# Layer 2 rewritten: row transforms kept on chip, first product with still weights, output product in small units

## The chip, the cores and the metric

One core of a Trainium2 chip runs the whole program in one launch. The metric is the device time of a run in microseconds (us). All data is fp32.

## What is computed

The input is 4 images of 192 channels, 256 x 256. Each of two layers first normalises its input over 32 groups of channels and adds its result to what it was given (this follows from the kernel and the lines of the reference below, cut to what matters).

```python
# layer 1: a 1x1 product over channels, then a filter on the spectrum of each 8x8 patch
y = jnp.einsum('oc,bchw->bohw', w_proj, x)
yp = jnp.fft.irfft2(jnp.fft.rfft2(patches_8x8(y)) * fft_filter)
# layer 2
x1 = _c1x1(x, conv1_w)                                # 192 -> 48 channels
x_0, x_05, x_1 = x1[:, :16], x1[:, 16:32], x1[:, 32:48]
Fre = _frft2d(x_05.astype(C64), 0.5)                  # fractional Fourier transform
mag, pha = jnp.abs(Fre), jnp.angle(Fre)
mag_out = _c1x1(_c3x3(mag * mask1, mag_s_w, mag_s_b) * mask1
                + _c1x1(mag * mask2, mag_f_w, mag_f_b) * mask2, mag_w, mag_b)
pha_out = _c1x1(pha, pha_w, pha_b)
ifrft = jnp.abs(_frft2d(polar(mag_out, pha_out), -0.5))
fre = jnp.fft.rfft2(x_1)
mo = _c1x1(jnp.abs(fre), conv_1_w, conv_1_b)
po = _c1x1(jnp.angle(fre), conv_1_w, conv_1_b)
x_1o = jnp.fft.irfft2(polar(mo, po))
x_0o = _c1x1(x_0, conv_0_w, conv_0_b)
return _c1x1(jnp.concatenate([x_0o, ifrft, x_1o], axis=1), conv2_w)   # 48 -> 192
```

The mask `mask1` is a square of 181 x 181 in the middle, where the magnitude goes through a 3x3 convolution.

## The kernel before

Every transform is a product with a matrix of 256 points on TensorE. Layer 1 (`first_statistics`, `patch_filter`) leaves its result in a DRAM array `x1`; the change leaves it alone. `mixing_weights` then makes the small matrices of layer 2.

Layer 2 alternates two blocks, each on all engines, with a barrier between them:

- `rows_and_output(k, rn, on)` does the first product and the row transforms of image `rn`, and the output product of image `on`, in 32 stripes of 8 rows. `conv1` (L949) takes each 128 pixels of x1 as the stationary operand and moves 48 columns of weights: 32 matmuls a stripe. VectorE adds the bias (L1006), then `rows` multiplies by the fractional matrix (L962) and the real DFT (L965) and transposes the plain channels (L968). ScalarE empties PSUM (L1045), and the results go to DRAM (`t_f`, `t_r`, `r_0`). `conv2` (L936) multiplies 6 times a stripe by 512 columns; VectorE adds x1 to it (L999), which was loaded again (`x_out<-x`), and ScalarE's queue stores the result (`out<-x_out`). Both x1 loads have four slots.
- `spectra(k, n)` loads the row results back. GpSimd gathers 8 frequency columns of 16 channels into a block of 128 partitions (L1247, L1249), and `columns` (L1281) transforms it. ScalarE and VectorE make magnitude and half tangent (`root`, `polar`, L1384 to L1526). A column block needs four matmuls of 512 columns. When all 33 blocks of x_05 are there, the mixing runs block by block: `mix` (L1303 to L1313), `turn_of`, `waves` (sine and cosine), `form`, transposes (L1322), the back product (L1332), and a store to `w_f`. The 17 blocks of x_1 follow in the same way. Then the planes are loaded again and the inverse column transforms run (`COLS_C_F`, `COLS_C_R`; L1281, L1275), with stores to `r_f` and `r_r`.

A matmul of fp32 shows as two records in the trace, a transpose as one. In `polar` the add of squares of the next block stands between two steps of this block:

```python
v.scalar_tensor_tensor(out=work[:, :], in0=squares[:, slot, SIDE:2 * SIDE], ...).then_inc(chain_a, 1)
if more:
    add_squares(n, number + 1, 1 - slot)
dve.wait_ge(chain_a, link + 1)
v.reciprocal(work[:, :], work[:, :]).then_inc(chain_a, 1)
```

## Time and profile before

| | us |
|---|---|
| median of 3 runs (8172.7 to 8185.17) | 8176.79 |
| the profiled execution | 8164.11 |
| its span in the trace | 8162.4 |
| TensorE busy | 7322.5 (90%) |
| VectorE busy | 4242.3 (52%) |
| ScalarE busy | 2237.6 (27%) |
| GpSimd busy | 655.6 (8%) |
| mean granted TensorE clock | 0.913 |
| moved by DMA | 1520.86 MB, 186 GB/s on average |

Busy times are sums over the whole span. The stages differ much, so the windows below, stage by stage, say more than these shares.

### The profile page before, as it was taken

What the parts mean: (1) busy time and instruction counts of PE and PEld (TensorE: products, weight loads), DVE (VectorE), ACT (ScalarE), POOL (GpSimd) and SP (SyncE); (2) the same over time, 40 slices, a digit from 0 to 9 for tenths busy, and PEclk for the clock granted to TensorE, in tenths of its full rate; (3) what the DMA queues carried; (4) which work ended last, traced back from release to release, by engine and by line L of the source; (5) the groups of instructions that cost most, each with busy time, mean ns of one, the idle gap of its engine ahead of it and who ended that gap; (6) DMA issues with size and microseconds to landing.
All of it is one profiled execution on the core that took longest, in us unless ns stands there. A gap on an engine that the chain in (4) does not pass through costs nothing. (4 is left out here: it accounts for less than half of the span.)

```text
span 8162.4 us, 125971 instructions
## 1 busy us (share of the span) xinstructions
PE 7322.5 (90%) x41794; PEld 4963.9 (61%) x41794; DVE 4242.3 (52%) x6985; ACT 2237.6 (27%) x4578; POOL 655.6 (8%) x886
## 2 busy tenths in 40 slices
PE   0899999999998899988998999899898899899966
PEld 0677777777776785644765554677464567555422
DVE  6678787887665104671222764222656122376333
ACT  0344444444443002351000443000335100144300
POOL 0000000000000002013000212100201300111300
PEclk9999999999999678999888999888899888899977
DMA  7989899898885652123999102899412499811299
GB/s 262 250 234 272 231 264 261 236 265 242 171 176 120 164 151 73 51 70 106 298 305 283 35 30 97 230 299 314 113 50 69 125 309 308 246 40 40 93 267 301
DMA packets 470544, 1520.86 MB, mean 186 GB/s; under 512 B 76502, under 2 KB 225622, under 8 KB 377942
## 3 DMA queue, kind: packets, MB, share of 16 engines
q1 hardware_dynamic: 335890, 1044.86, 48.3%
q10 hardware_dynamic: 120516, 320.57, 11.7%
q0 software_dynamic: 13824, 151.00, 5.7%
q8 instruction: 227, 3.72, 0.2%
q14 instruction: 87, 0.71, 0.0%
HBM read 962.48 MB, written 553.78 MB: 186 GB/s over the span
## 5 line engine op out<-in xcount | busy, mean ns | idle before, releaser
L949 PEld LDWEIGHTS ps_conv<-w_conv,x_rows 96*128 96x128 f32 x8192 | 1227.6, 226 | 467.5 <-issue 466.3
L949 PE MATMUL ps_conv<-w_conv,x_rows 96*128 (+1 forms) x8192 | 1186.7, 303 | 132.1 <-DMA x_rows<-x 131.0
L999 DVE TENSOR_TENSOR x_out<-ps_out,x_out 128x512 f32<-128x512 f32 x768 | 531.1, 692 | 1356.4 <-PE ps_out L936 1356.4
L434 PE MATMUL ps_y<-w_proj,x_tiles 64*128 64x192 f32 x12288 | 1143.9, 333 | 34.7 <-ACT x_tiles L502 31.8
L936 PE MATMUL ps_out<-branches,mix_conv 96*128 96x512 f32 x1536 | 969.2, 739 | 139.7 <-DMA x_out<-x 139.7
L434 PEld LDWEIGHTS ps_y<-w_proj,x_tiles 64*128 64x128 f32 x12288 | 993.2, 188 | 97.2 <-issue 35.5
L457 PEld LDWEIGHTS ps_o<-basis,z_basis 128*128 128x128 f32 x6144 | 736.9, 194 | 313.1 <-issue 310.9
L457 PE MATMUL ps_o<-basis,z_basis 128*128 128x128 f32 x6144 | 835.1, 287 | 2.4 <-DVE x_rows L551 2.4
L513 ACT ACTIVATE y_px<-ps_y 128x768 f32<-128x768 f32 x512 | 414.7, 810 | 1346.3 <-PE ps_y L434 1346.1
L1045 ACT ACTIVATE rows_f<-ps_rows_f 128x512 f32<-128x512 f32 x128 | 76.4, 597 | 2295.1 <-PE ps_rows_i L968 2295.1
L502 ACT ACTIVATE x_tiles<-x_rows,minus_mean 128x256 f32<-128x256 f32 x1536 | 662.7, 497 | 29.4 <-DMA x_rows<-x 29.4
L543 DVE TENSOR_TENSOR z_basis<-ps_z,gain 128x768 f32<-128x768 f32 x512 | 486.9, 951 | 350.9 <-PE ps_z L446 324.2
L1247 POOL TENSOR_TENSOR cols<-plane,ones_channels 128x256 f32<-128x256 f32 x328 | 281.0, 857 | 4448.4 <-DMA plane<-t_f 2397.5
L551 DVE TENSOR_TENSOR x_rows<-ps_o,x_rows 128x768 f32<-128x768 f32 x512 | 488.2, 954 | 179.4 <-PE ps_o L457 179.3
L220 DVE BATCH_NORM_STATS2 stat_recs<-stat_ring 128x512 f32 (+1 forms) x768 | 489.5, 679 | 119.8 <-DMA stat_ring<-x 119.7
L1281 PE MATMUL ps_cols<-frft,cols 128*128 128x512 f32 x1056 | 468.9, 607 | 86.7 <-POOL cols L1249 86.7
L1332 PE MATMUL ps_back<-ifrft,flipped 128*128 128x512 f32 x1056 | 486.1, 604 | 22.9 <-ACT flipped L1410 22.9
L446 PE MATMUL ps_z<-y_px,basis 64*64 64x384 f32 x4096 | 453.4, 513 | 57.6 <-DVE z_basis L543 55.8
L558 DVE BATCH_NORM_STATS2 x_recs<-x_rows 128x512 f32 (+1 forms) x768 | 481.2, 682 | 32.9 <-DVE x_rows L551 30.7
L936 PEld LDWEIGHTS ps_out<-branches,mix_conv 96*128 96x128 f32 x1536 | 296.5, 227 | 291.4 <-issue 289.4
L1006 DVE TENSOR_TENSOR conv_px<-ps_conv,conv_row 128x384 f32<-128x384 f32 x256 | 130.9, 553 | 657.8 <-PE ps_conv L949 657.8
L1281 PE MATMUL ps_cols<-ifrft,cols 128*128 128x512 f32 x1024 | 440.1, 592 | 0.0
(147 smaller groups left out, 7076.7 us busy)
## 6 DMA issues: line engine op xcount, KB each, us to landing
x_rows<-x SPq DMA_DIRECT2D x256, 1536.0 KB, 22.3
x<-x_rows SPq DMA_DIRECT2D x128, 1536.0 KB, 15.9
x_out<-x SPq DMA_DIRECT2D x256, 768.0 KB, 22.9
out<-x_out ACTq DMA_DIRECT2D x256, 768.0 KB, 13.3
stat_ring<-x POOLq DMA_DIRECT2D x96, 1536.0 KB, 14.9
stat_ring<-x SPq DMA_DIRECT2D x32, 1536.0 KB, 7.1
t_f<-rows_f ACTq DMA_DIRECT2D x128, 256.0 KB, 12.2
plane<-w_f ACTq DMA_DIRECT2D x32, 1024.0 KB, 5.3
```

The source lines that it names most:

```text
L220: ins = self.nc.vector.bn_stats(self.recs[:, j, r, :], self.ring[:, slot, r * RECORD:(r + 1) * RECORD])
L434: ins = nc.tensor.matmul(y_ps[:, i, t * C:(t + 1) * C], xr[rows, slot, h, t * P:(t + 1) * P], k.w_proj[rows, n, h, :], start=(h == 0), sto ...
L457: ins = nc.tensor.matmul(out, z_sb[:, at % 2, at_z:at_z + P], k.basis[:, 1, :], start=True, stop=True)
L502: ins = nc.scalar.activation(xr[:, at % RING, h, :].rearrange("c (t y x) -> c t y x", t=4, y=PATCH), columns_of(xt[:, slot, h, :], at).rea ...
L543: nc.vector.tensor_tensor(z_sb[:, at % 2, :].rearrange("p (b f) -> p b f", b=2), z_ps[:, :, 0:2 * C], bcast(k.gain[:, :, :, :].rearrange(" ...
L551: nc.vector.tensor_tensor(part, o_ps[:, 0:PARTS, :].rearrange("c h (y x) -> c h y x", y=PATCH), part, ALU.add).then_inc(o_added, 1)
L558: ins = nc.vector.bn_stats(recs[:, h, record, :], columns_of(xt[:, slot, h, :], at - 1, 2))
L936: nc.tensor.matmul(o_ps[:, q, :], k.mix2[:, q, :], br[:, slot, part * 512:(part + 1) * 512], start=True, stop=True).then_inc(o_made, 1)
L949: ins = nc.tensor.matmul(s_ps[:, xh, y * C1:(y + 1) * C1], xt[:, slot, h, px:px + P], k.w1[:, rn, h, :], start=(h == 0), stop=(h == 1))
L999: nc.vector.tensor_tensor(x1p, o_ps[:, q, :], x1p, ALU.add).then_inc(o_summed, 1)
L1281: ins = mm(cols_ps[:, slot, :], cols[:, slot, h, ri, :], table[:, h, at:at + 2 * SIDE], start=(h + ri == 0), stop=(h + ri == 2))
L1332: ins = mm(back_ps[:, :], flip[:, slot, h, ri, :], table[:, h, at:at + 2 * SIDE], start=(h + ri == 0), stop=(h + ri == 2))
```

## The change

All of layer 2 is one block, `second_layer`, written out without loops, for the images 0 to 3 and a last pass:

- **First product.** The weights are the stationary operand (64 rows of the 192 input channels by 48 outputs in 64 columns), x1 moves by 512 columns. Two stripes and two halves of the columns use the four quarters of the array: 12 matmuls in each of 32 rounds (`conv1`). ScalarE adds the bias. `turn_px` transposes the 48 channels, 8 transposes a round, and VectorE puts x_05 and x_1 into a plane on chip (`move_turned`). The plain channels are stored to `r`. Loads of x1 have two slots.
- **Rows and columns on chip.** `rows_of` does the row transforms from that plane, and ScalarE writes them in the order in which the column blocks read them. The arrays `t_f` and `t_r` are gone, and so are GpSimd's gathers and the loads of planes. Every store is now issued by GpSimd.
- **Columns and mixing in groups.** 17 blocks of x_1 come first, then 32 of x_05 (one fewer). They run in six groups of columns (`F_GROUPS`) and six of mixing (`M_GROUPS`); in all but two places the next group's columns come before the last two blocks of mixing.
- **Inverse transforms** (`inverse_f`, `inverse_r`) of image n - 1 run in the rounds of image n, one unit of each a round.
- **Output product** of image n - 1 is cut into 128 units of 256 pixels on each half of the array (`out_unit`), with one PSUM buffer, spread by `out_points` over 147 places among image n's columns and mixing. 42 lie behind a column block, of which 6 behind a group's last, and 86 in mixing: 42 in the 24 blocks that hold the masked square, 44 in the other 25. Six of those 25 have one unit and 19 have two. The buffers of x1, results and branches have two slots. In the last pass the 32 rounds hold the inverse transforms alone, and the 128 units follow alone.

```diff
-def give_credits(k):
-def rows_and_output(k, rn, on):
-def spectra(k, n):
...
+N_R, N_F = 17, 32
+N_MIX = N_R + N_F
+F0 = N_R
+ROUNDS = STRIPES
+UNITS = 4
+N_OUT = STRIPES * UNITS
+RING = 12
+F_GROUPS = ((0, 10), (10, 17), (17, 26), (26, 34), (34, 42), (42, 49))
+M_GROUPS = ((0, 9), (9, 17), (17, 25), (25, 33), (33, 41), (41, 49))
+R_DONE = 1
+LOW_BLOCK, HIGH_BLOCK = LO // BLK, HI // BLK
...
+def out_points():
+    order = [("F", i) for i in range(*F_GROUPS[0])]
+    for g, (first, last) in enumerate(M_GROUPS):
+        for i in range(first, last):
+            if i == last - 1 and g != R_DONE and g + 1 < len(F_GROUPS):
+                order += [("F", j) for j in range(*F_GROUPS[g + 1])]
+            order += [("mid", i), ("end", i)]
+        if g == R_DONE:
+            order += [("F", j) for j in range(*F_GROUPS[g + 1])]
+    total = len(order)
+    return {point: (p * N_OUT // total, (p + 1) * N_OUT // total) for p, point in enumerate(order)}
...
+                def load_x1(n, i):
+                    if i < 2:
+                        need(sp, made, n * N_MIX)
+                    need(sp, conv_made, n * ROUNDS + i - 1)
+                    for half in range(2):
+                        stripe = (i // 2) * 4 + half * 2 + i % 2
+                        sp.dma_start(xt[half * PC:(half + 1) * PC, i % 2, :, :],
+                                     x1v[n, stripe]).then_inc(x_in[i % 2], 16)
...
+                def load_waves(m, c):
+                    if c < 2:
+                        for slot in range(2):
+                            sp.wait_ge(w_out[slot], (m + 1) * SENT_ALL[slot])
+                    else:
+                        sp.wait_ge(if_made, m * 32 + 2 * c - 2)
+                        sp.wait_ge(ir_made, m * 32 + 2 * c - 2)
+                    for half in range(2):
+                        sp.dma_start(v_f[:, c % 2, half], v_f_src[m, c][:, half]).then_inc(v_f_in[c % 2], 16)
+                    sp.dma_start(v_r[:, c % 2], v_r_src[m, c]).then_inc(v_r_in[c % 2], 16)
...
+                def load_out(m, s):
+                    slot, turn = s % 2, m * (STRIPES // 2) + s // 2
+                    need(sp, o_out[slot], turn * 48)
+                    sp.dma_start(x_low[:, slot, :], low_v("x1")[m, s, 0:P]).then_inc(o_in[slot], 16)
...
+                def store_out(m, s):
+                    slot = s % 2
+                    pool.wait_ge(o_summed, m * N_OUT + s * UNITS + UNITS)
+                    pool.dma_start(low_v("out")[m, s, 0:P], x_low[:, slot, :]).then_inc(o_out[slot], 16)
+                    for half in range(2):
+                        pool.dma_start(high_v("out")[m, s * 2 + half, P:C],
+                                       x_high[half * 64:(half + 1) * 64, slot, :]).then_inc(o_out[slot], 16)
...
+                def conv1(n, i):
+                    pe.wait_ge(x_in[i % 2], (n * (ROUNDS // 2) + i // 2 + 1) * 32)
+                    need(pe, s_moved, n * ROUNDS + i)
+                    if i == 0:
+                        need(pe, lifted, n * N_MIX)
+                    for h in range(PARTS):
+                        for half in range(2):
+                            for b in range(2):
+                                rows = slice(half * PC, (half + 1) * PC)
+                                ins = mm(s_ps[b * 64:(b + 1) * 64, half, :], k.w1[rows, n, h, :],
+                                         xt[rows, i % 2, h, b * 512:(b + 1) * 512], start=(h == 0), stop=(h == PARTS - 1))
+                    ins.then_inc(conv_made, 1)
...
+                def turn_px(n, i):
+                    pe.wait_ge(s_moved, n * ROUNDS + i + 1)
+                    need(pe, tr_moved, n * ROUNDS + i)
+                    if i == 0:
+                        need(pe, turned, n * N_MIX)
+                    for half in range(2):
+                        for t in range(4):
+                            ins = transpose(tr_ps[:, half, t, :], s_sb[:, i % 2, half, t * P:(t + 1) * P], eye[:, :])
+                    ins.then_inc(tr_made, 1)
...
+                def inverse_f(m, u):
+                    c, yb = u // 2, u % 2
+                    pe.wait_ge(v_f_in[c % 2], (m * (C0 // 2) + c // 2 + 1) * 32)
+                    need(pe, if_squared, m * 32 + u - 1)
+                    if u == 0:
+                        pe.wait_ge(spread, (m + 1) * N_MIX)
+                        pe.wait_ge(rowed, (m + 1) * N_MIX)
+                    for h in range(2):
+                        for ri, at in enumerate((SIDE, 0)):
+                            ins = mm(if_ps[:, u % 2, :], v_f[:, c % 2, h, ri, yb * P:(yb + 1) * P],
+                                     ifrft[:, h, at:at + 2 * SIDE], start=(h + ri == 0), stop=(h + ri == 2))
...
+                def columns(n, i):
+                    if i in (0, F0):
+                        pe.wait_ge(t_moved, n * 64 + (32 if i == 0 else 64))
+                    else:
+                        need(pe, lifted, n * N_MIX + i - 1)
+                    t, b = (t_r, i) if i < F0 else (t_f, i - F0)
+                    table, re, im = (dft, 3 * SIDE, 2 * SIDE) if i < F0 else (frft, SIDE, 0)
+                    for y in range(2):
+                        for ri, at in enumerate((re, im)):
+                            ins = mm(f_ps[:, i % 2, :], t[:, b, y, ri].rearrange("p j c -> p (j c)"),
+                                     table[:, y, at:at + 2 * SIDE], start=(y + ri == 0), stop=(y + ri == 2))
+                    ins.then_inc(made, 1)
...
+                def out_unit(m, u):
+                    s, t = u // UNITS, u % UNITS
+                    slot, at = s % 2, t * SIDE
+                    if t == 0:
+                        pe.wait_ge(o_in[slot], (m * (STRIPES // 2) + s // 2 + 1) * 80)
+                    need(pe, o_summed, m * N_OUT + u)
+                    if u == 0:
+                        pe.wait_ge(ir_moved, (m + 1) * 32)
+                    for half in range(2):
+                        rows = slice(half * 64, half * 64 + C1)
+                        mm(out_ps[:, half, 0:SIDE], k.w2_low[rows, :], br[rows, slot, at:at + SIDE], start=True, stop=True)
+                    mm(out_ps[:, 0, SIDE:2 * SIDE], k.w2_high[0:64 + C1, :], br[0:64 + C1, slot, at:at + SIDE],
+                       start=True, stop=True).then_inc(o_made, 1)
...
+                def mix(n, i):
+                    b, behind = i - F0, i >= 2 and i not in (F0, F0 + 1)
+                    need(pe, turned, n * N_MIX + i - 1)
+                    pe.wait_ge(rooted, n * N_MIX + (i + 2 if LOW_BLOCK <= b < HIGH_BLOCK else i + 1))
...
+                    outs(n, ("mid", i))
+                    pe.wait_ge(phased, n * N_MIX + i + 1)
+                    mm(mix_ps[:, i % 2, 1, :], k.mix[:, FOURIER if i < F0 else ANGLE, :], phase[:, i % 2, :],
+                       start=True, stop=True).then_inc(mixed, 1)
+                    if behind:
+                        back(n, i - 2)
+                    outs(n, ("end", i))
...
+                def columns_of_group(n, g):
+                    for i in range(*F_GROUPS[g]):
+                        columns(n, i)
+                        outs(n, ("F", i))
...
+                for n in range(NB + 1):
+                    for i in range(ROUNDS + 1):
+                        if n < NB and i < ROUNDS:
+                            conv1(n, i)
+                        if n > 0 and i < ROUNDS:
+                            inverse_f(n - 1, i)
+                        if n < NB and i > 0:
+                            turn_px(n, i - 1)
+                        if n > 0 and i < ROUNDS:
+                            inverse_r(n - 1, i)
+                    if n == NB:
+                        for u in range(N_OUT):
+                            out_unit(n - 1, u)
+                        continue
+                    for u in range(32):
+                        rows_of(n, u)
+                    columns_of_group(n, 0)
+                    for g, (first, last) in enumerate(M_GROUPS):
+                        for i in range(first, last):
+                            if i == last - 1 and g != R_DONE and g + 1 < len(F_GROUPS):
+                                columns_of_group(n, g + 1)
+                            mix(n, i)
+                        if g == R_DONE:
+                            for u in range(32, 64):
+                                rows_of(n, u)
+                                if u in (38, 46):
+                                    to_partitions(n, N_R - 2 + (u == 46))
+                                if u in (40, 48):
+                                    back(n, N_R - 2 + (u == 48))
+                            columns_of_group(n, g + 1)
+                    for i in (N_MIX - 2, N_MIX - 1):
+                        to_partitions(n, i)
...
+                def polar(n, i, more):
+                    slot = i % 2
+                    dve.wait_ge(rooted, n * N_MIX + i + 1)
+                    need(dve, halved, n * N_MIX + i)
+                    need(dve, phased, n * N_MIX + angles[0])
+                    link = (n * N_MIX + i) * 2
+                    v.scalar_tensor_tensor(out=work, in0=squares[:, slot, SIDE:2 * SIDE], scalar=1e-30,
+                                           in1=mag(i), op0=ALU.max, op1=ALU.add).then_inc(chain_a, 1)
+                    if more:
+                        add_squares(n, i + 1)
+                    dve.wait_ge(chain_a, link + 1)
+                    v.reciprocal(work, work).then_inc(chain_a, 1)
+                    if more:
+                        negative(n, i + 1)
+                    dve.wait_ge(chain_a, link + 2)
+                    v.tensor_tensor(half_tan(i), flat[:, slot, 1, :], work, ALU.mult).then_inc(halved, 1)
...
+                def polar_group(n, g):
+                    first, last = F_GROUPS[g]
+                    add_squares(n, first)
+                    negative(n, first)
+                    for i in range(first, last):
+                        polar(n, i, i + 1 < last)
+                        outs(n, ("F", i))
...
+                def add_out(m, u):
+                    s, t = u // UNITS, u % UNITS
+                    slot, at = s % 2, t * SIDE
+                    dve.wait_ge(o_made, m * N_OUT + u + 1)
+                    part = x_low[:, slot, :].rearrange("p (h f) -> p h f", h=2)[:, :, at:at + SIDE]
+                    v.tensor_tensor(part, out_ps[:, :, 0:SIDE], part, ALU.add)
+                    part = x_high[:, slot, at:at + SIDE]
+                    v.tensor_tensor(part, out_ps[:, 0, SIDE:2 * SIDE], part, ALU.add).then_inc(o_summed, 1)
...
-        give_credits(k)
-        rows_and_output(k, 0, None)
-        with nc.Fori(0, NB - 1) as n:
-            spectra(k, n)
-            rows_and_output(k, n + 1, n)
-        spectra(k, NB - 1)
-        rows_and_output(k, None, NB - 1)
+        second_layer(k)
```

On TensorE, a column group of the spectra before (L1281 is `columns`; rows of registers and branches are part of the loop):

```order
L1281 MATMUL ps_cols<-frft,cols 128x512 [waits c_lifted]
L1281 MATMUL ps_cols<-frft,cols 128x512 x3
L1267 ISA
L1270 ISA [waits c_staged]
L1281 MATMUL ps_cols<-frft,cols 128x512 [waits c_lifted]
L1281 MATMUL ps_cols<-frft,cols 128x512 x3
```

The same place now, in image 1 (L1187 is `columns`, L1202 and L1203 `out_unit`; `l_o_summed` is raised by VectorE's add of a unit):

```order
L1187 MATMUL ps<-dft,plane 128x512 [waits l_lifted]
L1187 MATMUL ps<-dft,plane 128x512 x3
L1202 MATMUL ps<-branches,w_conv_low 128x256 [waits l_o_summed]
L1202 MATMUL ps<-branches,w_conv_low 128x256
L1203 MATMUL ps<-branches,w_conv_high 128x256
L1187 MATMUL ps<-dft,plane 128x512 [waits l_lifted]
L1187 MATMUL ps<-dft,plane 128x512 x3
```

Each column block is now followed by an output unit, and each unit waits for the add of the unit before.

On VectorE at that place, before (one turn of `polar`):

```order
L1517 SCALAR_TENSOR_TENSOR work<-squares,magnitude 128x256
L1503 ISA
L1504 TENSOR_TENSOR squares<-squares 128x256 [waits c_squared]
L1521 ISA
L1522 RECIPROCAL work<-work 128x256 [waits c_chain_a]
```

and now (L1468 to L1477 are `polar`, L1454 the add of squares of the next block, L1546 and L1548 the add of a unit):

```order
L1468 SCALAR_TENSOR_TENSOR shared<-squares,plane 128x256 [waits l_phased,l_halved,l_rooted]
L1454 TENSOR_TENSOR squares<-squares 128x256 [waits l_squared]
L1473 RECIPROCAL shared<-shared 128x256 [waits l_chain_a]
L1459 TENSOR_SCALAR plane<-shared 128x256 [waits l_lifted]
L1477 TENSOR_TENSOR plane<-shared 128x256 [waits l_chain_a]
L1546 TENSOR_TENSOR x_low<-ps,x_low 128x2x256 [waits l_o_made]
L1548 TENSOR_TENSOR x_high<-ps,x_high 128x256
L1468 SCALAR_TENSOR_TENSOR shared<-squares,plane 128x256 [waits l_phased,l_halved,l_rooted]
```

The adds of a unit stand between two turns of `polar`; the rest of the turn keeps its order.

On TensorE, a round of image 1 (L1117 is `conv1`, L1142 `inverse_f`, L1129 `turn_px`, L1154 `inverse_r`); before, the first product and the inverse transforms lay in different blocks:

```order
L1117 MATMUL ps<-plane,w_conv_4 64x512 [waits l_s_moved,l_x_in1]
L1117 MATMUL ps<-plane,w_conv_4 64x512 x11
L1142 MATMUL ps<-ifrft,shared 128x512 [waits l_if_squared,l_v_f_in0]
L1142 MATMUL ps<-ifrft,shared 128x512 x3
L1129 MATMUL ps<-eye,shared 128x128 [waits l_tr_moved,l_s_moved]
L1129 MATMUL ps<-eye,shared 128x128 x7
L1154 MATMUL ps<-irfft,shared 128x256 [waits l_ir_moved,l_v_r_in0]
L1154 MATMUL ps<-irfft,shared 128x256
```

A round waits for one load of x1 and, in every second round, for waves of the image before.

## Rows read from the trace of the kernel before

**Rows 1.** Windows by stage: length, busy us of PE, PEld, DVE, ACT, POOL, clock, DMA, GB/s

```profile
2683.00:3122.00 439.00, 437.34 (x2292) 368.33 (x2292) 31.69 (x62) 33.94 (x89) 0.00 (x0) 0.69 0.58 145
3122.00:3840.00 718.00, 652.06 (x2110) 354.44 (x2109) 407.81 (x816) 268.65 (x544) 151.13 (x196) 0.96 0.20 68
3840.00:4440.00 600.00, 569.17 (x2731) 414.94 (x2732) 161.35 (x250) 34.51 (x90) 0.00 (x0) 0.83 1.03 294
4440.00:5145.00 705.00, 641.44 (x2038) 344.80 (x2037) 409.01 (x815) 268.21 (x541) 147.82 (x193) 0.96 0.21 70
...
7770.00:8162.00 392.00, 242.07 (x396) 96.04 (x396) 134.19 (x196) 0.00 (x0) 1.48 (x2) 0.78 1.00 291
```

**Rows 2.** Order of time in a column run: start us, length, engine, line

```profile
4521.34 0.60 ACT L1384 ACTIVATE squares<-ps_cols 128x512 f32<-128x512 f32 x1 [1.57 <-DVE half_tangent L1526]
...
4521.97 0.42 DVE L1504 TENSOR_TENSOR squares<-squares 128x256 f32<-128x256 f32 x1
4522.31 1.75 DVE L1522 RECIPROCAL work<-work 128x256 f32<-128x256 f32 x1
...
4524.41 0.41 DVE L1526 TENSOR_TENSOR half_tangent<-wave,work 128x256 f32 x1
...
4525.83 1.75 DVE L1522 RECIPROCAL work<-work 128x256 f32<-128x256 f32 x1
```

**Rows 3.** Windows of L1281 on PE: length, busy us (records), clock, DMA, GB/s

```profile
5800.00:5900.00 100.00, 100.00 (x232) 1.00 0.00 0
```

**Rows 4.** Order of time in mixing, inner band, then the blocks of x_1

```profile
4661.43 1.39 PE L1303 MATMUL ps_mix<-magnitude,mix 128*128 x8
...
4668.93 1.39 PE L1303 MATMUL ps_mix<-magnitude,mix 128*128 x8
...
4955.62 0.60 PE L1322 MATMUL ps_flip<-eye,wave 128*128 128x128 f32 x4
...
4956.06 0.60 PE L1313 MATMUL ps_mix<-phase,mix 128*128 128x256 f32 x2
...
4956.85 0.48 DVE L1560 TENSOR_SCALAR mixed_mag<-ps_mix,mix_bias 128x256 f32<-128x256 f32 x1 [0.92 <-PE ps_mix L1313]
...
4960.68 0.68 DVE L1580 TENSOR_TENSOR wave<-wave,mixed_mag 128x512 f32<-128x512 f32 x1
...
4960.95 0.60 PE L1322 MATMUL ps_flip<-eye,wave 128*128 128x128 f32 x4
```

**Rows 5.** Order of time at the first mixing block behind a column run

```profile
3283.67 1.22 PE L1309 MATMUL ps_mix<-magnitude,mix 128*128 128x256 f32 x2 [9.78 <-DVE phase L1550]
```

**Rows 6.** Order of time in layer 1, PE: quarter tiles, full array, half tiles

```profile
2593.77 0.88 PE L446 MATMUL ps_z<-y_px,basis 64*64 64x384 f32 x8
2594.57 1.60 PE L457 MATMUL ps_o<-basis,z_basis 128*128 128x128 f32 x12
2596.11 2.22 PE L434 MATMUL ps_y<-w_proj,x_tiles 64*128 64x192 f32 x24
```

**Rows 7.** DMA issues of x1 rows: in the first rows stage, then on the page

```profile
x_rows<-x SPq DMA_DIRECT2D x22, 1536.0 KB, 8.9
...
x_rows<-x SPq DMA_DIRECT2D x256, 1536.0 KB, 22.3
```

**Rows 8.** Groups by line: the add of the output product

```profile
L999 DVE TENSOR_TENSOR x_out<-ps_out,x_out 128x512 f32<-128x512 f32 x768 | 531.1, 692 | 1356.4 <-PE ps_out L936 1356.4
```

**Rows 9.** Order of time on PE in the last output stage

```profile
7940.34 8.80 PE L936 MATMUL ps_out<-branches,mix_conv 96*128 96x512 f32 x12 [3.89 <-DMA x_out<-x]
7950.94 5.41 PE L936 MATMUL ps_out<-branches,mix_conv 96*128 96x512 f32 x12 [1.80 <-DMA x_out<-x]
7961.57 8.44 PE L936 MATMUL ps_out<-branches,mix_conv 96*128 96x512 f32 x12 [5.22 <-DMA x_out<-x]
```

**Rows 10.** DMA issues in the last output stage, KB each, us to landing

```profile
out<-x_out ACTq DMA_DIRECT2D x54, 768.0 KB, 11.7
x_out<-x SPq DMA_DIRECT2D x50, 768.0 KB, 17.0
```

1266 lines of the change are left out of this document (543 added, 723 removed).

## The prediction

> **What bounds the kernel now.** I read the windows by stage first, then the order of time inside single stages, then the groups by line. The windows [rows 1] cut the span into layer 1 (the 2683 us before the first of them, which the change leaves alone) and layer 2: first rows 439, spectra 718, then per image rows with the output of the image before (600) and spectra (705), and the output of the last image (392). Images 2 and 3, the 2625 us between, are like image 1. So of the 8162 us the change works on 5479. The stages have different limits. Rows with output move 294 GB/s at a DMA share of 1.03: transfers bound them, though TensorE is 95% busy at a clock of 0.83. The first rows stage has no output, a DMA share of 0.58 and a clock of 0.69: TensorE bounds it. The spectra are bound by TensorE (91% busy, 0.96) with a DMA share of 0.21. The gain on offer is the overlap: saturated DMA in one stage, idle DMA in the other.
>
> Inside the spectra, one column block takes about 3.5 us: VectorE's reciprocals start 3.52 us apart [rows 2], and TensorE needs 8 records of 100/232 us, 3.45 us [rows 3]. A mixing block takes 7.50 us in the inner band and 5.33 us elsewhere [rows 4], TensorE bound; VectorE's own steps, from 4956.85 to the end of the product at 4961.36, fill 4.5 us of it [rows 4]. Between a column run and mixing TensorE idles 9.8 us [rows 5].
>
> **The change, part by part.** I cost each new stage at these durations.
>
> *Image 0.* Layer 2 starts some 7 us later (about twenty small VectorE steps of 0.3 us): 2690. Then 32 rounds. A round has 12 quarter-tile matmuls of 512 columns and 8 transposes. Four quarter tiles of 384 columns take 0.80 us from start to start [rows 6], where one full matmul of 384 columns would take 0.65: they overlap. So 12 of 512 take 3 x 0.80 x 512/384 = 3.2 us, 6.4 at half clock; I take 4.5, since TensorE waits here. The loads have two slots, and a slot is reloaded only when its product is done; a lightly loaded 1.5 MB load lands in 8.9 us [rows 7]. Two rounds are 8.9 + 0.5 issue + 4.5 = 13.9, a round 7.0, the phase 233 with its last steps. Before, the same took 439. Then the spectra: row products of x_1, 32 x 2 x 258 columns at 3.45/4 us per 512, 30 us; 49 column blocks at 3.45 plus six changes between columns and mixing (two of 10 us as in [rows 5], four of 6.5, since the next group's columns run first), 215; mixing 24 x 7.50 + 25 x 5.33, less 3.4 for each of four blocks without a back product, 299; the fractional row products 32 x 1.72 and two back products, 63; the last two back products 10. Sum 850 against 439 + 718 = 1157.
>
> *Rounds of images 1 to 3.* A round also takes one inverse unit of the image before: 3.45 + 0.86 us, and the transposes 0.9 (four in 0.43, [rows 4]). TensorE: 3.2 + 3.45 + 0.86 + 0.9 = 8.4 us. The transfers: 1.57 MB of x1, 0.39 of waves, 0.39 of stores, 2.36 MB, at the 294 GB/s of [rows 1] 8.0 us. Both are near; I take 9.2, so 294, and 17 for filling and for the wait on the last wave store: 311. ScalarE (one copy of 1024, a square, a root, about 2.1 us) and VectorE (2.3 us) lie beside it.
>
> *The column groups of images 1 to 3.* This is the term that eats the gain. The output units share one PSUM buffer, so unit u waits until u-1 is added. In the written order TensorE has block, unit, block, unit; VectorE has polar(i), add, polar(i+1), add, and polar(i) holds in its middle the add of squares of block i+1. So: add of unit u-1, then unit u, then block i+1, then ScalarE's square, then VectorE's add of squares, reciprocal, sign, product, then the add of unit u. Nothing in this ring overlaps. Its length: unit 1.0 (a pair of half-tile matmuls of 256 columns: six pairs of 192 take 2.22 us [rows 6], so 0.48; one of 256 columns 0.43; a handoff), block 3.45, square 0.60 with 0.18 around it, then 0.34 to the reciprocal, 2.10 from it to the product of the half tangent and 0.41 for that [rows 2], add 1.1 (0.69 for 512 elements [rows 8], 0.41 for 256): 9.2 us, against 3.45 without units. 42 units lie at these points, 36 inside a group and 6 at its last block, where no column follows.
>
> TensorE idles 4.7 us of each turn. In the last output stage bursts after idle times of 3.9 and 5.2 us take 8.80 and 8.44 us, and one after 1.8 us takes 5.41 [rows 9]: the granted clock has fallen to the lower level, 1.2 GHz, and comes back late, which costs 3.0 to 3.4 us. A burst of 4.5 us of work has less to lose: I take 2.3 (between nothing and 4.5, if it ran at 1.2 GHz throughout). A turn is 11.5 us, and the groups 36 x 11.5 + 6 x 7 (first block, last polar and add, table load) + 10 = 466.
>
> The Trainium skill (TensorEngine Tiling, Key Properties) says that a change of tiling mode drains TensorE. Each unit changes it twice. The trace agrees as far as it goes: 0.80 instead of 0.65 us for the four quarter tiles in [rows 6] holds two such changes. By the rule a unit would cost some 0.1 us more, which makes 11 us over the 108 turns.
>
> *Mixing of images 1 to 3* holds the other 86 units. In the inner band (42) each adds its 1.05 us to a TensorE that is the bound: 180 + 44. Elsewhere the ring of adds decides: add 1.15, VectorE's own 4.5, add 1.05, unit 1.0: 7.7 us for 19 blocks, 5.9 for the 6 with one unit: 182. Together 406. An image is 311 + 30 + 466 + 406 + 63 + 10 = 1286 against 600 + 705 = 1305, three of them 3858.
>
> *The end.* The last image's inverse transforms are now alone: 32 x 4.3 and the first load, 149. Then 128 units alone. A unit with its add is 2.3 us warm, 3.3 at the lower clock; a stripe of four 9 to 13, I take 11. Before, four slots kept DMA at a share of 1.0, 11.5 us a stripe; now there are two, so a slot's turn is 11 us of work, a store and a load of 2 MB in five issues. At the landings of [rows 10] (11.7 and 17.0 us under four slots) two stripes would be 40 us; unloaded, by the 8.9 of [rows 7], 29. I take 32, so 16 a stripe, 510. The stage of 392 becomes 660 with the inverse transforms.
>
> **Sum:** 2690 + 850 + 3858 + 149 + 510 + 5 = 8062, 100 less than the span of 8162.4. The profiled execution took 8164.1, 13 below the median 8176.8 of the three; against that median I say **8075 us**. What image 0 gains (307) the end gives back (267), and the images between hardly move.
>
> **Rivals.**
> (B) The clock holds in the column groups, since the rings are regular: 36 x 2.3 x 3 = 248 less, 7827. Against it stand the long bursts of [rows 9]; for it, that a burst after 1.8 us was full.
> (C) The other side: two load slots are too shallow. From the end of a product to the second next there are 2 x 9.2 - 3.2 - 0.5 = 14.7 us; a load that lands later makes TensorE wait, and it is DMA that then bounds the rounds. On the page loads of this size have a median of 22.3 us [rows 7]: 26 us per two rounds, 3.8 more each, 365 over 96 rounds, 8440. For it: share near 0.9, and the waves, whose loads stand in SP's queue ahead of the next x1. Against it: 22.3 was seen with more loads queued.
> (D) The lower clock lasts for the whole burst: 2.2 x 108 = 238 more, 8313. The Trainium skill (TensorE: Matmul & The Clock Gate, HAM oscillation) tells of a loop in which every burst behind a wait starts at the low clock. The trace agrees with the start [rows 9], but shows the return inside the burst.
> (E) The change does not do what it says: the quarter tiles do not overlap with 512 columns and new banks. Then 12 x 0.86 = 10.3 us a round, 6.3 more in 96 rounds and 4.2 more in image 0's 32: 740, 8815. Against it speak [rows 6].
> (F) The ring is not closed as I read it and TensorE runs a unit and a block in 4.6 us: 6.9 x 108 = 745 less, 7330.
>
> **How the numbers follow.** My forecast has 0.40 and its own range of 7950 to 8200 (a round 9.0 to 10, the end 430 to 570); B 0.15, C 0.22, D 0.12, E 0.04, F 0.03, and 0.04 for what I have not seen. The range takes in B and C: 7800 to 8430. About 0.2%, 16 us, is what a measurement of this kernel can tell from no change. Of my case 0.32 is faster by more than that and 0.04 each same and slower; with B, F and half of the unseen, faster is 0.52. Slower has nearly all of C, D, E and the rest: 0.42. Same 0.06.
>
> **What would show it.** The ring: reciprocals some 11 us apart in the column groups of images 1 to 3 (3.5 in image 0), TensorE idle there in pieces of over 4 us that end with the add of an output unit, and a granted clock of 0.7 to 0.8 (near 1.0 for B). The rounds: 9 to 9.5 us from product to product, and no idle time ended by a load of x1; for C, such waits and landings above 15 us. Products of one round in 3.2 us; for E, in 10. The stages: image 0 near 850, a later image near 1286, the end near 660. I am wrong if a later image is below 1150 or above 1400.

## The result, and the profile after

The changed kernel takes 7900.49 us, the median of four runs (7884.15 to 7913.53), against 8174.74 for the kernel before in the same job (8148.81 to 8185.17). The ratio is 0.967, with a 95% interval of 0.965 to 0.970. It is faster, by 274 us. I had said 8075, so the side was right, and the size that I forecast was less than half of what came. The time lies outside the 7950 to 8200 of my own case.

The profiled execution took 7903.66 us, its span is 7901.9. These are its windows by stage, with the columns of [rows 1] (length, busy us of PE, PEld, DVE, ACT, POOL with their instructions, granted clock, DMA share, GB/s): image 0's rounds and its spectra, image 1's rounds and its spectra with output units, the last inverse transforms alone, the last 128 units alone.

```profile
2680.00:2924.00 244.00, 155.39 (x1024) 61.65 (x1024) 32.40 (x128) 35.68 (x32) 32.05 (x64) 0.83 0.94 215
2924.00:3527.00 603.00, 568.83 (x1904) 320.52 (x1908) 347.81 (x736) 275.71 (x554) 26.54 (x49) 0.97 0.08 26
3527.00:3823.00 296.00, 270.16 (x1408) 125.60 (x1400) 51.72 (x192) 66.47 (x98) 55.87 (x97) 0.97 0.98 249
3823.00:4770.00 947.00, 797.95 (x2672) 440.68 (x2676) 465.10 (x993) 277.00 (x554) 78.81 (x145) 0.90 0.45 136
...
7254.00:7395.00 141.00, 139.24 (x384) 73.36 (x384) 24.34 (x64) 30.35 (x65) 22.09 (x32) 0.99 0.41 147
7395.00:7901.00 506.00, 303.93 (x768) 128.76 (x768) 130.89 (x256) 0.00 (x0) 52.65 (x97) 0.50 0.75 223
```

Images 2 and 3 are like image 1. Cutting each image where TensorE passes from one kind of product to the next gives this table. Every experiment below is read by it too.

| us | rounds | rows of x_1 | column stages | fractional rows | mixing stages | sum | forecast |
|---|---|---|---|---|---|---|---|
| start of layer 2 | | | | | | 2680 | 2690 |
| image 0 | 244 | 31 | 168 | 64 | 340 | 847 | 850 |
| images 1, 2, 3 | 297, 296, 294 | 31 | 416, 411, 416 | 64 | 436, 438, 441 | 1243, 1239, 1245 | 1286 each |
| last inverse, last units, end | | | | | | 648 | 664 |

Image 0 gained what I said (847 for 1157), and the end gave back what I said. The spans differ by 160 us (7902 for 8062), and 131 of them lie in the three images between, which take 1242 each where I had 1286 and where the kernel before took 1305.

The ring is there: a chain of steps over three engines, each waiting for the one before, that comes round once a column block. I call the time from one reciprocal to the next a turn. In order of time in image 1's first column group (start, length, engine, line; in brackets the idle time before and what ended it), beside [rows 2]:

```profile
3866.81 1.74 DVE L1473 RECIPROCAL shared<-shared 128x256 f32<-128x256 f32 x1
...
3868.94 0.68 DVE L1546 TENSOR_TENSOR x_low<-ps,x_low 128x512 f32<-128x512 f32 x1
3869.54 0.41 DVE L1548 TENSOR_TENSOR x_high<-ps,x_high 128x256 f32<-128x256 f32 x1
...
3870.01 0.70 PE L1202 MATMUL ps<-branches,w_conv_low 48*128 48x256 f32 x4 [4.22 <-DVE x_high L1548]
3870.65 0.78 PE L1203 MATMUL ps<-branches,w_conv_high 112*128 112x256 f32 x2
...
3871.22 5.26 PE L1187 MATMUL ps<-dft,plane 128*128 128x512 f32 x8
...
3876.51 0.60 ACT L1349 ACTIVATE squares<-ps 128x512 f32<-128x512 f32 x1 [8.78 <-PE ps L1187]
3877.14 0.43 DVE L1454 TENSOR_TENSOR squares<-squares 128x256 f32<-128x256 f32 x1 [6.85 <-ACT squares L1349]
3877.48 1.75 DVE L1473 RECIPROCAL shared<-shared 128x256 f32<-128x256 f32 x1
...
3922.29 1.74 DVE L1473 RECIPROCAL shared<-shared 128x256 f32<-128x256 f32 x1
...
3926.02 1.74 DVE L1473 RECIPROCAL shared<-shared 128x256 f32<-128x256 f32 x1
```

Reciprocal, add of a unit, next unit on TensorE, next block (5.26 us and not 3.60, so partly at the lower clock), square, add of squares, next reciprocal: 10.67 us from 3866.81 to 3877.48, and TensorE idles 4.22 of them. In image 0 the reciprocals are 3.43 us apart. The last two rows show what I had missed: a turn of 3.73 us. Seven of the 49 column blocks have no unit behind them. There TensorE goes straight on with the next block, and both the turn before and the turn behind are short (3.74 and 5.24 us); for the first block of an image there is only the turn behind. The 43 turns of an image are, in image 1, 24 long ones (10.6 to 12.3 us, mean 11.25), 12 such short ones, 6 of 3.5 at a group's end and one of 4.7 at the start.

The granted clock of this first group is 0.83:

```profile
3854.00:3937.00 83.00, 56.83 (x129) 25.34 (x130) 35.96 (x65) 20.09 (x43) 1.65 (x3) 0.83 0.15 43
```

In mixing a block of the inner band, beside [rows 4], with one unit and then with two:

```profile
4409.47 1.39 PE L1249 MATMUL ps<-plane,mix 128*128 128x181 f32 x8
...
4418.15 1.39 PE L1249 MATMUL ps<-plane,mix 128*128 128x181 f32 x8
...
4421.81 0.70 PE L1202 MATMUL ps<-branches,w_conv_low 48*128 48x256 f32 x4
...
4426.94 0.70 PE L1202 MATMUL ps<-branches,w_conv_low 48*128 48x256 f32 x4
...
4428.10 1.39 PE L1249 MATMUL ps<-plane,mix 128*128 128x181 f32 x8
```

That is 8.68 and 9.95 us where 7.50 stood before, so 1.2 for a unit, all on a busy TensorE. Last, the waits of TensorE (total us, times, longest) and the x1 loads of image 1's rounds, beside [rows 7] (KB, median us to landing):

```profile
PE ps L1202 <- DVE x_high L1548: 538.5, 267, 4.3
...
PE ps L1117 <- DMA plane<-x: 180.1, 63, 33.4
```

```profile
plane<-x SPq DMA_DIRECT2D x58, 768.0 KB, 11.5
```

Of the 538.5 us, 108 lie in the last stage and 430 in images 1 to 3. And the 12 quarter-tile products of one round (24 records), beside [rows 6], at full clock:

```profile
3644.37 2.81 PE L1117 MATMUL ps<-plane,w_conv 64*64 64x512 f32 x24
```

### The profile page after: what moved, and what is told of

It is laid out like the page before. It is cut to its first block and busy times, and to the rows that moved or that the text cites. A ratio compares the mean times of both kernels' runs of the same rounds, so it can differ in the third digit from the quotient of the medians.

```text
span 7901.9 us, 102252 instructions
## 1 busy us (share of the span) xinstructions
PE 6711.1 (85%) x38982; PEld 4136.8 (52%) x38982; DVE 4043.6 (51%) x7455; ACT 2398.8 (30%) x4658; POOL 590.8 (7%) x1070
## 5 line engine op out<-in xcount | busy, mean ns | idle before, releaser
L1202 PE MATMUL ps<-branches,w_conv_low 48*128 48x256 f32 x2048 | 470.9, 545 | 624.5 <-DVE x_high L1548 538.5
L1546 DVE TENSOR_TENSOR x_low<-ps,x_low 128x512 f32<-128x512 f32 x512 | 352.7, 689 | 714.6 <-PE ps L1203 714.6
L1202 PEld LDWEIGHTS ps<-branches,w_conv_low 48*128 48x128 f32 x2048 | 197.0, 234 | 939.7 <-DVE x_high L1548 615.4
L1454 DVE TENSOR_TENSOR squares<-squares 128x256 f32<-128x256 f32 x196 | 83.2, 425 | 1080.0 <-ACT squares L1349 1080.0
L1117 PE MATMUL ps<-plane,w_conv 64*64 64x512 f32 x3072 | 411.3, 672 | 181.0 <-DMA plane<-x 180.1
L1187 PE MATMUL ps<-frft,plane 128*128 128x512 f32 x1024 | 527.5, 671 | 4.5 <-ACT plane L1340 4.5
L1442 DVE TENSOR_TENSOR squares<-squares 128x256 f32<-128x256 f32 x128 | 54.5, 425 | 886.0 <-ACT squares L1320 886.0
L1142 PE MATMUL ps<-ifrft,shared 128*128 128x512 f32 x1024 | 479.7, 612 | 19.1 <-DMA shared<-w_f 19.1
L1203 PE MATMUL ps<-branches,w_conv_high 112*128 112x256 f32 x1024 | 481.3, 562 | 0.0
L1227 PE MATMUL ps<-ifrft,shared 128*128 128x512 f32 x1024 | 465.5, 597 | 9.3 <-ACT shared L1371 9.3
L1349 ACT ACTIVATE squares<-ps 128x512 f32<-128x512 f32 x196 | 117.0, 597 | 943.2 <-PE ps L1187 942.6
## 6 DMA issues: line engine op xcount, KB each, us to landing
plane<-x SPq DMA_DIRECT2D x256, 768.0 KB, 11.3
```

The costliest lines, as they stand in the source:

```text
L1142: ins = mm(if_ps[:, u % 2, :], v_f[:, c % 2, h, ri, yb * P:(yb + 1) * P], ifrft[:, h, at:at + 2 * SIDE], start=(h + ri == 0), stop=(h + ri ...
L1187: ins = mm(f_ps[:, i % 2, :], t[:, b, y, ri].rearrange("p j c -> p (j c)"), table[:, y, at:at + 2 * SIDE], start=(y + ri == 0), stop=(y + ...
L1202: mm(out_ps[:, half, 0:SIDE], k.w2_low[rows, :], br[rows, slot, at:at + SIDE], start=True, stop=True)
L1203: mm(out_ps[:, 0, SIDE:2 * SIDE], k.w2_high[0:64 + C1, :], br[0:64 + C1, slot, at:at + SIDE], start=True, stop=True).then_inc(o_made, 1)
L1227: ins = mm(back_ps, flip[:, i % 2, h, ri, :], table[:, h, at:at + 2 * SIDE], start=(h + ri == 0), stop=(h + ri == 2))
```

## The experiments

Twelve kernels ran. Each was timed in three rounds beside the kernel before; "it" below is the changed kernel unless another base is named, and the times are medians. They stand by subject; in time, 1, 2, 4 and 5 came first, then 3, 6, 9 and 10, then 7, 8 and 11, and 12 last. The kernel before took 8179, 8199, 8178 and 8175 us in these four jobs, so a difference of under some 25 us between kernels of different jobs is read from the stages and not from the medians.

**1. The adds ahead of the polar step.** The whole edit, on VectorE:

```diff
                     for i in range(first, last):
+                        outs(n, ("F", i))
                         polar(n, i, i + 1 < last)
-                        outs(n, ("F", i))
```

> The order of one engine alone changes: on VectorE the adds of an output unit stand before the polar step of their block, not behind it. Theory 1 (the closed ring): in the column groups of images 1 to 3 a turn is 10.6 to 12.3 us because the add of unit u waits behind a polar step that needs the next block, which stands behind unit u on TensorE. With the add ahead the ring is open: a turn becomes the longer of TensorE's 3.45 + 1.17 and VectorE's 3.4 + 1.1, so 4.6 us. The column stages of an image fall from 414 us to about 49 x 3.45 + 42 x 1.17 + 10 = 228, which is 186 an image and 560 in all: 7340 us, reciprocals 4.5 to 4.7 us apart, no idle pieces over 1 us ended by an output add, granted clock near 1.0. Theory 2 (the clock is what makes a turn long, not the order): blocks stay at 4.8 us and units at 1.8, a turn of 6.6, columns 305 us, so 7570. Theory 3 (VectorE or the output loads are the bound): turns above 6 us with the idle time of TensorE ended by a load of branches, 7700 or more.

Measured: 7339 us (0.897 of the kernel before, 0.895 to 0.898). The column stages of each image are 221.5 us for 414, and no other stage moved by more than 8. In the same group as above:

```profile
3865.33 1.75 DVE L1473 RECIPROCAL shared<-shared 128x256 f32<-128x256 f32 x1
3865.42 3.60 PE L1187 MATMUL ps<-dft,plane 128*128 128x512 f32 x8
...
3868.95 0.70 PE L1202 MATMUL ps<-branches,w_conv_low 48*128 48x256 f32 x4
...
3870.03 1.74 DVE L1473 RECIPROCAL shared<-shared 128x256 f32<-128x256 f32 x1
```

A turn is 4.70 us, the unit follows its block with no idle time, the block is back at 3.60. The closed ring cost 561 us, twice what the whole change gained. It was neither the clock by itself nor VectorE: VectorE does the work of a turn in less than half the time.

**2. A unit behind every column block.** `out_points` deals out one unit to each of the 49 column places and 79 to the 98 of mixing:

```diff
-    return {point: (p * N_OUT // total, (p + 1) * N_OUT // total) for p, point in enumerate(order)}
...
+    for point in order:
+        if point[0] == "F":
+            count = 1
+        else:
+            count = (seen + 1) * spare // others - seen * spare // others
+            seen += 1
+        points[point] = (at, at + count)
...
```

> The same 128 units, dealt out otherwise: one behind each of the 49 column blocks (42 before), 79 at the 98 places of mixing. My forecast counted 36 long turns an image; the trace of the changed kernel has 24, since a block without a unit opens the turn before it and the turn behind it. Theory 1 (closed ring, miscounted): with a unit at each block 37 turns of a group are long and 6 short, so 37 x 11.25 - 24 x 11.25 - 59 for the short ones that go = 87 an image more, mixing 7 x 1.24 less: 78 an image, 235 in all, 8135 us, which is near what I forecast for the change. Theory 2 (a unit costs what it costs wherever it lies; the seven blocks without one open nothing): seven units moved change nothing within 20 us, 7900.

Measured: 8149 us (0.996, 0.994 to 0.997): 249 more than it, where 235 were expected. The column stages are 507 us, mixing 431. Two units of the first group in a row; 37 turns an image are long now (mean 11.3) and only the last of each group is short:

```profile
3867.36 1.23 PE L1212 MATMUL ps<-branches,w_conv_low 48*128 48x256 f32 x4 [4.21 <-DVE x_high L1558]
...
3879.66 1.22 PE L1212 MATMUL ps<-branches,w_conv_low 48*128 48x256 f32 x4 [4.22 <-DVE x_high L1558]
```

This is nearly the kernel that I had costed without knowing it: 37 long turns where I had 36, and 74 us above my 8075. All but some 25 us of the change's gain of 274 hang on seven blocks an image without a unit.

**3. Both edits together.** Edits 1 and 2 in one kernel.

> Both edits together: adds ahead of the polar step on VectorE, and a unit behind each of the 49 column blocks. If the closed ring is what made a unit in a column group dear, a unit now costs 1.24 us in either place, and moving seven of them from mixing to the columns changes nothing: 7330 to 7345, where the same move cost 249 us with the adds behind. If moving units has a cost of its own (tile changes beside column blocks, clock), 7400 or more.

Measured: 7334 us (0.895, 0.892 to 0.897). The same seven units moved cost 249 us in a closed ring and nothing (5 us less, within the runs' spread) in an open one. Columns went from 221.5 to 230.3, mixing from 444 to 435.

**4. The clock by itself.** Ahead of each unit that waits in a ring:

```diff
...
+                        if n > 0 and i > F_GROUPS[g][0] and all(POINTS["F", j][1] > POINTS["F", j][0] for j in (i - 1, i)):
+                            need(pe, turned, n * N_MIX + nxt - 1)
+                            for j in range(8):
+                                mm(mix_ps[:, nxt % 2, 0, :], eye[:, :], dft[:, 0, 0:SIDE], start=True, stop=True)
                         outs(n, ("F", i))
```

> Nothing is taken away; ahead of each unit that has to wait for the add of the unit before (30 an image), TensorE runs eight products of 256 columns into a PSUM buffer of mixing that is free then, 3.45 us of work in a wait of 4.2 us. It prices the clock by itself. Theory 1 (part of a long turn is the clock): blocks that take 4.8 to 5.7 us and units of 1.2 to 2.4 go back to 3.45 and 1.17, a turn from 11.25 to 9.4, 1.85 x 30 x 3 = 165 us less: 7735, granted clock in the column groups from 0.75 to near 1.0. Theory 2 (the clock does not follow what TensorE does in these waits): turns stay at 11.2 or grow where the dummies are slow (6.9 us at half clock in a wait of 4.2, 2.7 x 90 = 240 more): 7900 to 8140.

Measured: 7715 us (0.943, 0.941 to 0.944). Column stages 356 us for 414.

```profile
3868.78 3.60 PE L1187 MATMUL ps<-dft,plane 128*128 128x512 f32 x8
3872.21 3.62 PE L1272 MATMUL ps<-dft,eye 128*128 128x256 f32 x16
3876.59 0.70 PE L1202 MATMUL ps<-branches,w_conv_low 48*128 48x256 f32 x4 [0.76 <-DVE x_high L1553]
```

A turn is 8.98 us: the ring is still closed, and its blocks take 3.60. TensorE still waits 0.76 us behind the filling work, so that work does not lengthen the ring. So of a long turn of 11.25 us the lower clock is 2.27. I had put 2.3 on it in the forecast, as a value between 0 and 4.5; that it fitted so well is luck. The Trainium skill (TensorE: Matmul & The Clock Gate, HAM oscillation) tells of a loop that waits, falls to the low clock and pays at every turn; it advises to restructure the loop so that TensorE keeps its clock. Run 1 is such a change, and filling the wait with useless work buys back a third of what that brings (185 of 561 us).

**5. Two PSUM buffers in the last stage.**

```diff
-        out_ps = ps[:, 6:8, :]
+        out_ps, out_two = ps[:, 6:8, :], ps[:, 0:2, :]
...
-                    need(pe, o_summed, m * N_OUT + u)
+                    two = m == NB - 1
+                    need(pe, o_summed, m * N_OUT + u - (1 if two and u else 0))
+                    into = out_two if two and u % 2 else out_ps
```

> In the last stage alone (128 units with nothing beside them) the units take turns in two PSUM buffers, so a unit no longer waits for the add of the one before. Now a unit is 2.44 us on TensorE at half clock and 1.05 of waiting, 3.5, and a stripe with its wait for the next load 15.8 us. Theory 1 (the ring of unit and add paces it): a stripe becomes 4 x 2.44 = 9.8 at half clock or less, then transfers bound it at about 12.5 us, since 32 stripes took 392 us before at a DMA share of 1.0: 32 x 3.3 = 105 less, 7795. Theory 2 (two load slots and the transfers pace it): the wait moves to the loads of branches and x1 and the stage stays at 500, 7890; then at most 20 us less.

Measured: 7849 us (0.960, 0.958 to 0.961): 51 less, half of the 105. The stage, and TensorE's wait for loads in it, before and after this edit:

```profile
7390.00:7842.00 452.00, 297.33 (x768) 128.60 (x768) 130.90 (x256) 0.00 (x0) 52.23 (x96) 0.50 0.83 248
```

```profile
PE ps L1202 <- DMA branches<-r: 80.3, 31, 11.1
...
PE ps L1204 <- DMA branches<-r: 145.6, 31, 11.5
```

The wait for adds is gone, and of its 108 us 65 came back as a wait for loads (80 before, 146 now). Both theories held a part: the ring of unit and add came first, the two load slots right behind it.

**6. Half of the inverse transforms' products.** Left out: two of the four products of each fractional unit.

```diff
-                        for ri, at in enumerate((SIDE, 0)):
+                        for ri, at in enumerate((SIDE,)):
...
```

> Half of each fractional inverse unit is left out (two of its four products, so the branch planes r and the output are not the reference's); its loads, copies and stores stay. It takes 1.72 us of TensorE's 8.3 out of each round of images 1 to 3. Theory 1 (transfers bound the rounds, DMA share 1.00 at 252 GB/s): the rounds stay at 290 to 297 us, TensorE only waits longer for the loads of x1, and the time falls by the last image's inverse transforms alone, 32 x 1.72 = 55: 7835 to 7845. Theory 2 (TensorE bounds them, 93% busy): a round falls from 9.27 to 7.6, the three stages by 45 to 55 each: 7690.

Measured: 7827 us (0.955, 0.952 to 0.958).

```profile
3528.00:3817.00 289.00, 230.79 (x1281) 104.81 (x1274) 51.94 (x192) 66.45 (x98) 56.09 (x97) 0.90 0.99 256
```

The rounds are 289 for 296 with 39 us less of TensorE's work in them; the last inverse transforms fell from 139 to 84. So transfers bound the rounds, and TensorE (270 of 296 us busy before this edit) is close behind. The time is 8 us below the range of the first theory, since the rounds did fall by 6 us an image.

**7. The same bytes in another shape.** One load of 12 whole rows of 128 channels in place of two over 64 partitions in pieces of 4 KB (other data).

```diff
-                    for half in range(2):
-                        stripe = (i // 2) * 4 + half * 2 + i % 2
-                        sp.dma_start(xt[half * PC:(half + 1) * PC, i % 2, :, :],
-                                     x1v[n, stripe]).then_inc(x_in[i % 2], 16)
+                    sp.dma_start(xt[:, i % 2, :, :].rearrange("p h f -> p (h f)"),
+                                 x1_plain[n, :, i * 7 * SIDE:(i * 7 + 12) * SIDE]).then_inc(x_in[i % 2], 16)
...
```

> The load of x1 for one round of the first product is replaced by one of the same 1.5 MB in another shape: 12 whole rows of each of the first 128 channels (12 KB in one piece, 128 partitions, one transfer) in place of two transfers over 64 partitions in pieces of 4 KB. The data are other channels, so the result is not the reference's. Everything else stays. Theory 1 (the shape of these loads sets the 219 to 252 GB/s at which the transfer engines are full in the rounds; the last stage, whose x1 loads lie over 128 partitions, reached 370 at the same share in the run with six slots): image 0's rounds fall from 245 us to 160 to 200, those of images 1 to 3 from 296 to TensorE's own 8.3 a round, 270: 7740 to 7780. Theory 2 (the rate in the rounds does not hang on the shape): 7885 to 7915.

Measured: 7755 us (0.949, 0.946 to 0.953). Image 0's rounds and image 1's:

```profile
2670.00:2862.00 192.00, 142.48 (x1024) 59.94 (x1024) 32.25 (x127) 35.70 (x32) 32.20 (x64) 0.88 0.76 274
3466.00:3732.00 266.00, 260.77 (x1408) 123.50 (x1400) 51.98 (x192) 66.33 (x98) 56.09 (x97) 0.99 0.78 277
```

With the same bytes the DMA share falls from 0.98 to 0.78 and the rate rises from 249 to 277 GB/s; the rounds are now TensorE's (261 of 266 us busy). The shape of the x1 loads bounds the rounds of the change, at 28 us an image and 52 in image 0.

**8. The second half's load on another queue.** ScalarE issues it behind its copy of the first product.

```diff
-                    for half in range(2):
+                    for half in range(1 if i > 1 else 2):
...
+                    if i + 2 < ROUNDS:
+                        stripe = (i // 2 + 1) * 4 + 2 + i % 2
+                        act.dma_start(xt[PC:2 * PC, i % 2, :, :], x1v[n, stripe]).then_inc(x_in[i % 2], 16)
```

> The x1 load of a round is two transfers, one for each 64 partitions, both issued by SyncE, one behind the other. Here the second is issued by ScalarE, behind its copy of the first product, so that the two run side by side. Theory 1 (one queue, or one half of the partitions at a time, holds the rate down): image 0's rounds fall from 245 to 215 or less and the later ones from 296 to 275: 7790 to 7820. Theory 2 (all transfer engines are full whatever queue issues, share 1.00 already): within 20 us of 7900.

Measured: 7831 us (0.958, 0.954 to 0.961), 70 less. Image 0's rounds and image 1's:

```profile
2689.00:2924.00 235.00, 152.15 (x1024) 60.86 (x1024) 32.40 (x128) 35.70 (x32) 32.05 (x64) 0.85 0.95 224
3529.00:3807.00 278.00, 263.31 (x1409) 124.18 (x1408) 51.61 (x191) 66.63 (x98) 55.87 (x97) 0.98 0.96 265
```

It lies between the theories: 235 for 244 in image 0, where I had said 215 or less, and 272 to 279 for 296 later. The second half is issued 0.6 us earlier than in the change, and both halves are in 12.9 us after the product's end for 14.6 (medians of image 1). The Trainium skill (DMA: Bandwidth & Descriptors) says of two transfers to disjoint halves of the partitions that they serialize whichever queue issues them, and advises one over 128. Run 7 agrees with the advice, though it changed the size of the pieces too; run 8 does not agree that a second queue brings nothing: the rate rose from 249 to 265 GB/s. How much of run 7 is partitions, how much is pieces and how much is the number of transfers was not tried apart.

**9. More use of the array in the last stage.** Two products over 128 rows behind each unit there, into a free buffer.

```diff
                         for u in range(N_OUT):
                             out_unit(n - 1, u)
+                            for j in range(2):
+                                mm(mix_ps[:, 0, 0, :], eye[:, :], dft[:, 0, 0:SIDE], start=True, stop=True)
```

> In the last stage, where the clock stands at 0.50 from its first unit to its last though TensorE is 62% busy, two products of 256 columns over the full array (128 rows) follow each unit into a free buffer, in the 1.1 us in which TensorE would wait for the add. Theory 1 (the clock stays low because the units leave TensorE too idle, or use too little of the array): with the waits filled the clock comes back to 1.0, a unit takes 1.17 and not 2.44, a unit's turn 2.3 to 2.9 and not 3.5, a stripe 13 and not 15.8 where the two load slots allow it: 7800 to 7850. Theory 2 (the clock stays low whatever is added): the two products take 1.72 us in a wait of 1.05, 128 x 0.67 = 86 more: 7985.

Measured: 7872 us (0.959, 0.956 to 0.962), 28 less than it. That is 22 above what the first theory gave and far from the 7985 of the second.

```profile
7390.00:7870.00 480.00, 346.45 (x1280) 209.65 (x1280) 130.84 (x256) 0.00 (x0) 52.23 (x96) 0.80 0.76 234
```

The clock is 0.80 for 0.50. The stage gained little: TensorE's wait for adds fell from 108 us to 17, but the one for loads rose from 80 to 109, since the loads hold the stage right behind the ring (experiment 5).

**10. A deep end.** Base: run 1. The last stage gets two PSUM buffers and six load slots in the free plane, and the first six x1 loads move into the last inverse transforms.

```diff
+        DEEP = 6
+        deep_low = plane[:, 0:DEEP * SPX].rearrange("p (s f) -> p s f", s=DEEP)
...
+                        if n == NB and i % 2 and i // 2 < DEEP:
+                            load_deep_x(i // 2)
...
```

> The adds ahead of the polar step (7339 us), and in the last stage two PSUM buffers and six load slots in the plane that is free by then, x1 of the first six stripes loaded during the last inverse transforms. Doubling the PSUM buffer alone gave 50 us: then TensorE waited 4 to 5 us a stripe for its load. Theory 1 (the two slots pace the stage): the wait goes, the stage is bound by transfers, 102 MB at the 291 GB/s of the last stage of the kernel before = 352 us, or by TensorE at half clock, 32 x 9.2 = 295, so 350 where 507 were: 7185. Theory 2 (the transfers of this stage go no faster than 248 GB/s however many slots): 102 MB are 413 us: 7245.

Measured: 7158 us (0.873, 0.870 to 0.875), 27 less than the better theory.

```profile
6900.00:7120.00 220.00, 220.00 (x575) 95.81 (x572) 97.65 (x192) 0.00 (x0) 37.72 (x71) 0.50 1.02 373
```

The stage is 320 us, where it was 508; the second buffer alone had brought 51 (run 5), so most of it is the slots and the early loads, which were not tried apart. Now TensorE is busy without a gap for 220 us and more, at a granted clock of 0.50 all through, while the transfers reach 373 GB/s.

**11. 112 rows for 48.** Base: run 10. The weights of the low products get zeros in the rows of the other half.

```diff
+                            mm(into[:, half, 0:SIDE], k.w2_wide[0:64 + C1, half, :], br_of(m, s)[0:64 + C1, at:at + SIDE],
+                               start=True, stop=True)
```

> The kernel of the deep end (7158 us), in whose last stage TensorE is 100% busy for 300 us and the granted clock stands at 0.50 all the time. Here, for the last image's units, the two products for channels 0 to 127 take 112 rows of the array in place of 48, with zeros as the weights of the other half: the same products, columns and results. Theory 1 (the clock answers to how much of the array is used, not to the busy share): it comes back to near 1.0, a unit takes 1.2 us and not 2.3, and transfers bound the stage, 105 MB at 370 GB/s = 285 us for 320: 7125. Theory 2 (the rows do not matter; it is the short products or the adds between): the clock stays 0.50 and the time 7158 within 10.

Measured: 7144 us (0.874, 0.871 to 0.878). The medians differ by 14 us, but the ranges (7135 to 7153, 7149 to 7164) overlap and the ratios to the kernel before do not differ (0.874 and 0.873), so a gain in time is not shown. The windows show the clock:

```profile
6824.00:7100.00 276.00, 194.82 (x720) 151.98 (x720) 122.30 (x241) 0.43 (x2) 48.56 (x89) 0.85 1.00 356
```

TensorE does the same products in 195 us of 276 and waits for loads the rest of the time, and still has 0.85, where 100% busy with narrower products had 0.50. Transfers bound the stage now. The edit changes two things, though: the rows, and the place. The two low products of run 10 lie on separate halves of the array and take 1.23 us at the lower clock; the two of run 11 both take the whole of it, one behind the other, and take 1.03 at the full clock, where the narrow pair takes 0.70 (run 1). Which of the two lifts the clock is open.

**12. Four edits in one.** Runs 1, 8, 10 and 11 together.

> The four edits that helped, in one kernel: adds ahead of the polar step, the second x1 load of a round issued by ScalarE, six load slots and two PSUM buffers in the last stage, and its low products over 112 rows. Theory 1 (the edits lie in different stages and add up): 7144 less the 70 us that the split load gave alone = 7075. Theory 2 (the stages push on each other: a round that runs ahead meets stores of the stage before, now shorter): some of the 70 is lost, 7100 to 7145.

Measured: 7079 us (7058 to 7086; ratio 0.864, 0.861 to 0.868). They add up (7144 less 70 is 7074). Image 1's rounds and the last stage:

```profile
3524.00:3796.00 272.00, 262.50 (x1409) 124.00 (x1408) 52.00 (x192) 66.69 (x98) 56.09 (x97) 0.98 0.96 271
...
6768.00:7040.00 272.00, 194.39 (x705) 152.13 (x706) 119.06 (x234) 0.18 (x1) 48.41 (x89) 0.85 0.99 356
```

This version beats both kernels: 822 us less than the change, 1096 less than the kernel before.

## Why the prediction was wrong in size

- **The step that failed** is "36 x 11.5" in the column groups of images 1 to 3. The price of a turn was right: 11.25 measured for 11.5, 2.27 of it the clock. The number was wrong. I counted the units inside a group and took each as one closed turn, a turn in which each step of the ring waits for the one before. But a turn is closed only if a unit lies behind both of its blocks. The last turn of a group is short whatever the units do (3.5 us), which leaves 37. The first block of an image has no unit and opens one of them, and the six others without a unit open two each: 24 are closed. The turns take 349 us an image and not the 438 of my count, 267 over three images. Run 2, which closes them all, takes 249 us more, and shows that this is the term. With this one term put right and the rest left, my sum would have been 8075 less 267, so 7808, which is 92 too low.
- **What partly hid it.** All that was not turns in the column and mixing stages took 503 us (852 - 349) for my 444. Two pieces can be named: a unit in mixing costs 1.2 us and not 1.05 (some 16 us over 86 units, the clock at 1.0 there), and the unit behind a group's last block waits 4.2 us in the ring as well (some 25). The rest, about 18 us an image, I did not take apart. With the turns the stages are 30 below my 882, 90 over three images. That the two misses have opposite signs is luck.
- **Rounds** were 296 us for 311: 9.2 us a round was right (9.24 with everything in it), the 17 on top did not come. My reason was half right. I took 294 GB/s from a stage with other loads; the rounds of the change run at 249 with the transfer engines full (run 7 shows that the shape of the x1 loads does it). TensorE's 8.4 us (8.3 in run 7) lay just below, and TensorE's waits for x1 are 20 us an image. My sign for this, no idle time ended by a load of x1, was wrong.
- **Image 0** (847 for 850) was right in sum. Its rounds were 244 for 233 and bound by transfers (share 0.94), not by the turn of two slots that I costed; its other stages made it up, 603 for 617. That the two cancel is luck.
- **The end** was right in sum (648 for 664), by a reasoning that was only partly so. I had units of a mixed clock; the clock stood at 0.50 throughout, so a unit's turn was 3.5 us. The slots cost less than I thought: a stripe took some 15.6 us for my 16, but 14 of them were units for my 11. Here too two misses cancel.
- **The rivals.** B (the clock holds) and D (it stays low for the whole burst) both fail on the ring: run 4 puts the clock at 2.27 us a turn. C (load slots too shallow) came in small. One load landed in 11.5 us, but a round needs two, and in image 1 both were in 14.6 us after the product's end (median), right at its 14.7; so TensorE waited for x1 in 11 or 12 rounds an image, 20 us and not the 122 of C. C was right that transfers bound the rounds. (Its 8440 lies just outside the range to 8430 that I said took it in.) E fails: the 12 quarter-tile products of a round took 2.81 us. F (the ring is not closed) is what run 1 makes of it, at 4.70 us a turn for my 4.6, and at 7339 us for my 7330; the kernel as written is not F, since its ring is closed.
